# A decoder layer on one core: an 18th slot for batch 3's group norm, routing later in the slots, low splits of the weights earlier

## Chip, cores, metric

One core of a Trainium2 chip. The metric is the device time of one execution in microseconds (us). All arithmetic is on float32, some of the matmul operands are rounded to the chip's float32r.

## What is computed

`x` is 4 x 256 x 256, `ctx` 4 x 256 x 128. Three sublayers follow one another, each with its residual and a layer norm:

```
x = layernorm(x + retention(x))            # 16 heads of 16, decay mask gamma**(i-j), group norm per head, silu gate, wo
x = layernorm(x + ssm(ctx, gate=x))        # in_proj, conv of 4 taps, silu -> u; x_proj -> dt, B, C; softplus -> delta
                                           # state = state*exp(delta*A) + delta*u*B ; y = sum(state*C) + D*u ; y*silu(x)
x = layernorm(x + experts(x))              # 8 experts, top 2; W1, W3, W2 shared, low-rank A1 B1, A3 B3, A2 B2 per expert
```

The state space part has 256 channels and 16 states, and is a true recurrence along the 256 tokens. The softmax of the routing is over 8 logits of a token.

## The kernel before

Each of the four batches goes through the three sublayers. The kernel is written out by hand for each engine (PE, DVE, ACT, POOL, SP), with semaphores; `need(engine, name, b, n)` waits until the n-th event of this name in batch b. An engine does its instructions in the order in which they are written, so the order is the schedule.

It runs in three parts.

**Prelude and slots** (`first` of each engine, up to about 147.7 us). The retention of all four batches, together with the state space part and the routing of batch 0, is spread over `SLOTS = 17` slots. `turn(i)` (L80) gives the batch s and the quarter r of slot i: `(i + 2) // 4, (i + 2) % 4`. The quarters of a batch hold: r = 2, `values(s, 0)` and scores; r = 3, `chunk_state`; r = 0 of the next, `values(s, 1)`, the gate projection and `attention_out(s - 1)`; r = 1, group statistics and `group_mean`; r = 2, `group_var`; r = 3, `group_scale`, `norm_lin` (ACT), `gated` and `bias` (POOL). Slot 12 is (3, 2), slot 13 (3, 3), slot 14 (4, 0), slot 15 (4, 1) and slot 16 (4, 2), so for batch 3 the steps of r = 3 fall outside, into the first batch stage. `FIRST_UNITS` says in which slots the 16 scan units of batch 0 run. `HIGH_ACT` and `LOW_POOL` say in which slots the four expert weights are split in a high part (ACT, `split_high`, L848) and a low one (POOL, `split_low`, L579); a weight w has four pieces c. In slots 11 to 16 stand what batch 0 needs before its expert part: the transposition of x2, `logits`, the routing on DVE (`route`, parts 0 and 1), `route_rows` (RT), the masks spread over partitions (MK, MD), the expert inputs A1 and A3 and their masking (`masked_inputs`, `am_high`, `input_lows`, `second_masks`), and for batch 1 the input of its state space part: `context`, `conv_input`, `conv`, `conv_tanh`, `conv_gate` (which gives u), `low_rank` (PE, and a copy to `dbl` on ACT, L769), `step_size` (DT on PE), `softplus_exp`, `softplus_log`, `step_small`, `step_sum` and `inputs` (POOL, L559).

**Batch stages** (`stage(b, b - 1, b + 1)` for b = 1, 2, 3). The expert part of batch b - 1 runs in 14 steps n (`MAIN`), and among them the state space part of batch b: each of its 16 units is decay (ACT, L732), drive (POOL, `drive_unit`, L572), scan (DVE, L1576), product with C (DVE, L1584) and a transposing sum into `acc` (PE, `add_states`). `SCANS[n]` and `SUMS[n]` say which units belong to step n. Scans of even units are held in PSUM bank gen1, of odd ones in `ret`. `z_gate` (DVE) and `token_z` (PE) prepare the gate of the state space output. At the end of the stage the routing of batch b and the input of batch b + 1 are prepared. In the first stage there stand, besides, what is left of batch 3's retention: `norm_lin(3)`, `group_scale(3)` at n = 1, `gated(3)` and `bias(3)` at n = 2, `attention_out(3)` at n = 3, the residual sum and statistics on DVE (`attended`) at n = 4, and its norm on ACT at n = 5.

**The last stage** does the expert part of batch 3 alone.

PSUM banks: the short matmul results go in turn through banks 2, 3, 4, 0, 1 (`bank_of`); after the last scores, banks are given out by name (`OWN_BANK`, `LATE_BANK`). A matmul waits until the earlier user of its bank has been read (`gen_use`, `emptied`). The retention output of batch s is in `rets[s % 2]`, that is `ret` and the bank `a2p1`.

SP issues the loads in order, and each wait holds up what is behind it: after the load of the last B3 piece come the wait for the gate of batch 0, tokens of batch 2, the feed-forward weights, a wait for the gate of batch 1, tokens of batch 3, then weight 2 (`second_projection(2)`, which waits for four low splits), and from then on `spread(b)`: it writes `dbl` (B and C of all tokens) to memory and loads it back broadcast over the partitions, two states at a time.

## Time and profile before

| | us |
|---|---|
| median of 3 runs | 438.93 (438.08 to 443.56) |
| the profiled execution | 438.93 |
| its span, first to last instruction | 437.1 |
| PE busy | 368.7 (84%) |
| DVE busy | 309.6 (71%) |
| POOL busy | 217.5 (50%) |
| ACT busy | 186.3 (43%) |

Lines of a timeline give start, duration, engine, line, operation, tiles (out<-in) with shapes and count, and in brackets how long the engine was idle before and what ended that. The durations of merged lines run from the first start to the last end. L1060 is the line of a helper through which nearly all matmuls go, so they are told apart by their tiles. A window's line gives its bounds and length, the busy us (and instructions) of PE, PE's weight loads, DVE, ACT and POOL, the granted clock of PE as a share of its upper level, and the DMA share and GB/s.

### The profile page before, as it was taken

Reading aid. Unit: us, or ns where it says so; the run is one execution under the profiler, and the core shown is the slowest. Engines: PE = TensorE matmul, PEld = TensorE weight load, DVE = VectorE, ACT = ScalarE, POOL = GpSimd, SP = SyncE. Lnnn points to the kernel's source line nnn. Section 1 sums busy time; section 2 is a strip of 40 time slices with the busy share of each in tenths; the row PEclk is TensorE's granted clock in tenths of the full one; section 3 lists DMA queues with packets and bytes.
Section 4 is the critical chain, followed back from the end, with each engine's and each line's share of the span. In section 5 each row is a group of like instructions: output and inputs, shape, how many; then the busy total and the mean of one; then the engine's idle time right before and its main releaser. Section 6 shows DMA issues by size and latency. Waiting matters only on the chain.

```text
span 437.1 us, 6996 instructions
## 1 busy us (share of the span) xinstructions
PE 368.7 (84%) x2476; PEld 316.3 (72%) x2476; DVE 309.6 (71%) x631; ACT 186.3 (43%) x444; POOL 217.5 (50%) x223
## 2 busy tenths in 40 slices
PE   3767678669697886999989799998979999999993
PEld 2545456557565775899878688987768898899982
DVE  5476987794687599698567999856799965552223
ACT  2584534534244863452265555226555421331110
POOL 6066874967428459283045666304666631242030
PEclk9968988898686969799999999999999999999998
DMA  6491631011010232120120332011033200000000
GB/s 206 171 372 56 216 123 25 24 31 79 1 36 21 80 98 96 49 84 1 30 71 25 121 97 75 0 40 62 24 121 97 73 0 1 1 25 1 0 1 24
DMA packets 13490, 29.12 MB, mean 67 GB/s; under 512 B 1928, under 2 KB 3216, under 8 KB 13200
## 3 DMA queue, kind: packets, MB, share of 16 engines
q1 hardware_dynamic: 11584, 25.27, 17.1%
q10 hardware_dynamic: 1872, 3.41, 2.6%
q8 instruction: 20, 0.33, 0.3%
q14 instruction: 14, 0.11, 0.1%
HBM read 27.49 MB, written 1.18 MB: 66 GB/s over the span
## 4 chain that ended last, share of the span: by engine, by line
PE 47%; DVE 23%; issue 12%; POOL 8%; ACT 7%; DMA 1%; SPq 1%; DVEq 0%; POOLq 0%; ACTq 0%
PE xf L1060 20%; PE a2p L1060 10%; PE gen L1060 8%; PE ret L1060 5%; DVE gen L1576 4%; PE acc L1060 4%; DVE ret L1576 3%; DVE ring L1642 3%; POOL wsplit L579 2%; DVE sc L1593 2%; DVE ring L1584 2%; DVE fth L1821 2%; DMA wattn_sb<-in_wattn 1%; POOL ring L572 1%; ACT L789 1%
## 5 line engine op out<-in xcount | busy, mean ns | idle before, releaser
L1060 PE MATMUL xf<-am,wsplit 128*128 128x256 f32 x672 | 95.1, 292 | 0.5
L1060 PEld LDWEIGHTS xf<-am,wsplit 128*128 128x128 f32 x672 | 86.6, 193 | 2.7 <-DVE work L1832 1.6
L572 POOL TENSOR_TENSOR ring<-decay,brow 128x512 f32<-128x512 f32 x48 | 60.8, 1283 | 17.6 <-PE acc L1060 16.9
L683 POOL TENSOR_TENSOR work<-work,ratioT 128x256 f32<-128x256 f32 x28 | 21.7, 773 | 92.2 <-DVE work L1832 84.9
L1060 PE MATMUL a2p<-work,wff_sb 128*128 128x256 f32 x224 | 58.5, 384 | 0.5 <-POOL work L683 0.5
L1821 DVE SCALAR_TENSOR_TENSOR fth<-fth,xf 128x256 f32<-128x256 f32 x56 | 23.3, 416 | 44.6 <-ACT fth L1000 44.4
L1000 ACT ACTIVATE fth<-xf 128x256 f32<-128x256 f32 x56 | 21.1, 376 | 76.6 <-PE xf L1060 74.7
L1060 PE MATMUL acc<-ident,ring 128*128 128x128 f32 x256 | 38.7, 285 | 14.2 <-DVE ring L1584 10.2
L1060 PE MATMUL xf<-x2s,wsplit 128*128 128x256 f32 x336 | 49.7, 298 | 0.2
L1060 PEld LDWEIGHTS acc<-ident,ring 128*128 128x128 f32 x256 | 30.6, 146 | 24.1 <-DVE ring L1584 13.3
L1060 PEld LDWEIGHTS xf<-x2s,wsplit 128*128 128x128 f32 x336 | 44.0, 194 | 1.8 <-DVE work L1832 0.7
L1060 PEld LDWEIGHTS a2p<-work,wff_sb 128*128 128x128 f32 x224 | 39.8, 192 | 4.5 <-POOL work L683 0.9
L1576 DVE TENSOR_TENSOR_SCAN gen<-gen,ring 128x512 f32<-128x512 f32 x24 | 29.4, 1225 | 5.5 <-POOL ring L572 3.1
L572 POOL TENSOR_TENSOR ring<-xpad,brow 128x512 f32<-128x512 f32 x16 | 20.7, 1300 | 24.1 <-DVE xpad L1667 16.9
L1576 DVE TENSOR_TENSOR_SCAN ret<-ret,ring 128x512 f32<-128x512 f32 x24 | 29.4, 1225 | 0.1
L732 ACT ACTIVATE decay<-dt_w,nega 128x255 f32<-128x255 f32 x32 | 14.3, 498 | 27.4 <-DVE ring L1642 27.4
L1642 DVE TENSOR_TENSOR_SCAN ring<-decay,ring 128x512 f32<-128x512 f32 x16 | 25.0, 1564 | 0.0
L1832 DVE TENSOR_TENSOR work<-fth,xf 128x256 f32<-128x256 f32 x56 | 23.6, 421 | 1.9
L610 POOL TENSOR_TENSOR ring<-ring,am 128x512 f32<-128x512 f32 x13 | 20.6, 1584 | 3.3 <-DVE ring L1642 3.3
L1060 PE MATMUL gen<-xT_sb,wattn_sb 128*128 128x256 f32 x40 | 14.7, 530 | 7.9 <-DMA wattn_sb<-in_wattn 3.2
L602 POOL TENSOR_TENSOR rs<-ve,mhalf 128x2 f32<-128x2 f32 x12 | 8.7, 729 | 24.3 <-DVE ve L1629 24.3
L1584 DVE TENSOR_TENSOR ring<-gen,crow 128x512 f32<-128x512 f32 x24 | 16.6, 692 | 2.9 <-DVE gen L1576 0.5
(308 smaller groups left out, 741.2 us busy)
## 6 DMA issues: line engine op xcount, KB each, us to landing
brow<-bc_dram SPq DMA_DIRECT2D x26, 256.0 KB, 3.5
crow<-bc_dram SPq DMA_DIRECT2D x24, 256.0 KB, 3.3
work<-in_wsp SPq DMA_DIRECT2D x3, 896.0 KB, 9.0
wff_sb<-in_wff SPq DMA_DIRECT2D x2, 896.0 KB, 7.8
am<-bc_dram SPq DMA_DIRECT2D x1, 1536.0 KB, 9.9
brow<-bc_dram ACTq DMA_DIRECT2D x6, 256.0 KB, 3.7
wattn_sb<-in_wattn SPq DMA_DIRECT2D x1, 1280.0 KB, 5.6
xT_sb<-in_xT SPq DMA_DIRECT2D x4, 256.0 KB, 3.7
```

The costliest lines, as they stand in the source:

```text
L572: pool.tensor_tensor(ring[:, i % RING], du_of(b)[:, j].unsqueeze(1).broadcast_to([P, UN, S]), brow[:, c % 2], ALU.mult).then_inc(sem["driv ...
L579: pool.tensor_tensor(wflat[:, 1, w, cs], raw_block(w, c), wflat[:, 0, w, cs], ALU.subtract).then_inc(sem["w_low"], 1)
L610: pool.tensor_tensor(unit, unit, first_c[:, c * UN:(c + 1) * UN], ALU.mult).then_inc(sem["out_ready"], 1)
L683: pool.tensor_tensor(xs[:, n % 4], fq[:, m % 2], ratioT[:], ALU.mult).then_inc(sem["xs_ready"], 1)
L732: act.activation(to[:, n, 1:], delta_of(b)[:, j, 1:], ACT.Exp, scale=nega[:, j, s_:s_ + 1]).then_inc(sem["decay_ready"], 1)
L1000: act.activation(fth[:, n % 2], xf[XF_BANK[n]][:, 0], ACT.Tanh, scale=0.5).then_inc(sem["th_ready"], 1)
L1060: return pe.matmul(o, l, r, skip_group_check=True, **kw)
L1576: dve.tensor_tensor_scan(bank_, bank_, flat(ring[:, i % RING]), 0.0, ALU.mult, ALU.add).then_inc(sem["state_ready"], 1)
L1584: dve.tensor_tensor(ring[:, i % RING], decay_of(b, i), crow[:, c % 2], ALU.mult).then_inc(sem["out_dve"], 1)
L1642: dve.tensor_tensor_scan(flat(unit), flat(decay[:, i % 2]), flat(unit), 0.0, ALU.mult, ALU.add).then_inc(sem["state_ready"], 1)
L1821: dve.scalar_tensor_tensor(fs[:, n % 2], fth[:, n % 2], 1.0, o[:, 0], ALU.add, ALU.mult).then_inc(sem["s_ready"], 1)
L1832: dve.tensor_tensor(product, fs[:, n % 2], o[:, 1], ALU.mult).then_inc(sem["q3_ready"], 1)
```

## The change

- There are 18 slots. The steps of r = 3 for batch 3 (`group_scale`, `norm_lin`, `gated`, `bias`) stand in slot 17, and `attended(2)` on ACT in slot 16. In the first stage `attention_out(3)` is at n = 2, its sum at n = 3 and its norm at n = 4.
- `z_gate` goes from n = 2 to n = 3 in all stages.
- Routing in the slots: `route` part 1 goes on DVE behind scores, gate and group variance of slot 12; RT, MK and MD go from slot 12 to 13, MK and MD behind `low_rank`; DT, RW and the two `base` sums go to slot 15; on ACT `weighed`, `conv_tanh`, `routed`, `spread`, `am_high(2, 3)`, the `dbl` copy (behind `am_high`), softplus and the first decays are each a slot later; `masked_inputs` of A3 and `second_masks` a slot later.
- Low splits stand one in each slot from before slot 0 (two there) to slot 5 and from 8 to 15, high splits of weight 2 in slots 9 to 12; SP loads weight 2 right behind weight 3.
- The two retention banks are swapped: odd batches use `ret`. `decays(1, 1)` waits for `norm_lin(3)` in place of `norm_lin(2)`, PE's shrink at n = 2 of the first stage no longer for `norm_lin(3)`.
- In the stages `low_rank(nb)` stands on PE ahead of the down products of n = 12.

```diff
-SLOTS = 17
+SLOTS = 18
...
-        uses += {9: [("Z", 0)], 11: [("LG", 0), ("IN", 1)], 12: [("A1", 0), ("RT", 0), ("A3", 0), ("MK", 0), ("MD", 0)],
-                 13: [("DBL", 1)], 14: [("DT", 1), ("RW", 0)]}.get(i, [])
+        uses += {9: [("Z", 0)], 11: [("LG", 0), ("IN", 1)], 12: [("A1", 0), ("A3", 0)],
+                 13: [("RT", 0), ("DBL", 1), ("MK", 0), ("MD", 0)], 15: [("DT", 1), ("RW", 0)]}.get(i, [])
...
-LATE_BANK = {"VAR": 2, "RT": 3, "MK": 4, "MD": 3, "KV": 0, "DBL": 1, "GATE": 0, "OUT": 1, "MEAN": 0, "DT": 0}
+LATE_BANK = {"VAR": 2, "KV": 3, "RT": 4, "DBL": 3, "MK": 0, "MD": 1, "GATE": 4, "OUT": 1, "MEAN": 0, "DT": 0}
...
-HIGH_ACT = {..., 8: (3, 3), 11: (2, 0), 12: (2, 1), 13: (2, 2), 14: (2, 3)}
-LOW_POOL = {7: ((0, 0), (0, 1)), 8: ((0, 2), (0, 3)), 9: ((1, 0), (1, 1)), 10: ((1, 2), (1, 3), (3, 0)), 11: ((3, 1), (3, 2), (3, 3)),
-            12: ((2, 0),), 13: ((2, 1),), 14: ((2, 2),), 15: ((2, 3),)}
+HIGH_ACT = {..., 8: (3, 3), 9: (2, 0), 10: (2, 1), 11: (2, 2), 12: (2, 3)}
+LOW_POOL = {0: (0, 2), 1: (0, 3), 2: (1, 0), 3: (1, 1), 4: (1, 2), 5: (1, 3),
+            8: (3, 0), 9: (3, 1), 10: (3, 2), 11: (3, 3), 12: (2, 0), 13: (2, 1), 14: (2, 2), 15: (2, 3)}
...
-        rets = [ret, a2p[1]]
+        rets = [a2p[1], ret]
...
SP:
             second_projection(3)
+            second_projection(2)
             sp.wait_ge(sem["gen_filled"], FILLED["GATE", 0])
...
             tokens(3)
-            second_projection(2)
...
POOL, slots:
                 bias(0)
+                split_low(0, 0)
+                split_low(0, 1)
...
-                    if i == 14:
+                    if i == 15:
                         second_masks(b)
-                    if i == 15:
                         inputs(nb)
                         drive_unit(nb, 0)
                         drive_unit(nb, 1)
+                    if i == 17:
+                        bias(B - 1)
...
POOL, stage:
-                    if n == 2 and fb == 0:
-                        gated(B - 1)
-                        bias(B - 1)
-                    if n == 5 and fb == 0:
+                    if n == 4 and fb == 0:
                         root(B - 1, ve1, rs1, "r1_ready", 7, "r1_pow")
...
ACT, slots:
-                    if r == 2 and 1 < s < B:
+                    if r == 2 and s > 1:
                         attended(s - 2)
...
+                    if i == 12:
                         weighed(b)
-                    if i == 12:
                         act.wait_ge(sem["w_low"], 3 * PER_W)
                         conv_input(nb)
+                    if i == 13:
+                        conv_tanh(nb)
                         routed(b)
-                        conv_tanh(nb)
                         spread(b)
-                    if i == 13:
                         am_high(b, (0, 1))
+                    if i == 14:
+                        am_high(b, (2, 3))
                         low_rank(nb)
-                        am_high(b, (2, 3))
-                    if i == 14:
+                    if i == 15:
                         softplus_exp(nb)
                         softplus_log(nb)
-                    if i == 15:
+                    if i == 16:
                         ratios(b)
                         decays(nb, 0)
                         start_y(nb)
+                    if i == 17:
                         decays(nb, 1)
...
ACT, stage:
-                    if n == 0 and fb == 0:
-                        attended(B - 2)
-                    if n == 1 and fb == 0:
-                        norm_lin(B - 1)
-                    if n == 5 and fb == 0:
+                    if n == 4 and fb == 0:
                         attended(B - 1)
...
PE, slots:
                     if i == 12:
                         expert_inputs(b, "A1", A1)
+                        expert_inputs(b, "A3", A3)
+                    if i == 13:
                         route_rows(b)
-                        expert_inputs(b, "A3", A3)
+                        low_rank(nb)
                         spread_rows(b, "MK", 0)
                         spread_rows(b, "MD", 1)
-                    if i == 13:
-                        low_rank(nb)
-                    if i == 14:
+                    if i == 15:
                         step_size(nb)
                         spread_rows(b, "RW", 2)
                         base(b, 1)
-                    if i == 15:
                         base(b, 0)
...
PE, stage:
-                if n == 2 and fb == 0:
-                    need(pe, "ro_lin", B - 1, 2)
...
-                        if n == 3 and fb == 0:
+                        if n == 2 and fb == 0:
                             attention_out(B - 1)
...
                         logits(b)
+                        if nb is not None:
+                            low_rank(nb)
                     for m in sums.get(n, ()):
                         down(fb, m)
-                    if nb is not None and n == 12:
-                        low_rank(nb)
...
DVE, slots:
-                    if i == 12:
-                        route(b, 1)
                     if r == 1 and s <= B:
                         group_stats(s - 1)
...
                     if i == 12:
+                        route(b, 1)
                         conv(nb)
                     if i == 13:
                         conv_gate(nb)
                         masked_inputs(b, (0, 1))
+                        input_lows(b)
+                    if i == 14:
                         masked_inputs(b, (2, 3))
-                        input_lows(b)
...
DVE, stage:
-                    if n == 1 and fb == 0:
-                        group_scale(B - 1)
+                    if n == 3 and fb == 0:
+                        attended(B - 1)
                     if n == 4 and fb == 0:
-                        attended(B - 1)
-                    if n == 5 and fb == 0:
                         norm_shift(B - 1, mv1, rs1, nm1, "r1_pow", "r1_shift")
-                    if n == 2 and b is not None:
+                    if n == 3 and b is not None:
                         z_gate(b)
```

## Rows read from the trace of the kernel before

**Rows 1.** Windows: the slots, then the three batch stages.

```profile
30.00:147.70 117.70, 89.80 (x700) 69.52 (x699) 89.56 (x181) 51.17 (x112) 77.44 (x62) 0.85 0.22 73
147.70:233.30 85.60, 75.97 (x476) 67.94 (x474) 65.65 (x129) 41.38 (x104) 42.34 (x40) 0.92 0.19 58
233.30:309.30 76.00, 70.20 (x467) 61.87 (x466) 62.38 (x121) 37.71 (x96) 37.94 (x37) 1.00 0.18 60
309.30:385.00 75.70, 70.80 (x484) 63.67 (x484) 57.55 (x117) 31.26 (x83) 36.57 (x36) 1.00 0.14 43
```

**Rows 2.** Timeline of POOL in the slots.

```profile
94.81 2.21 POOL L579 TENSOR_TENSOR wsplit<-work,wsplit 128x448 fp32r<-128x448 f32 x2
...
137.30 3.44 POOL L625 TENSOR_TENSOR am<-dmask,am 128x512 fp32r<-128x512 f32 x2
...
149.81 1.79 POOL L559 TENSOR_TENSOR decay<-decay,u 128x512 f32<-128x512 f32 x1 [2.84 <-DVE decay L1557]
151.68 2.49 POOL L572 TENSOR_TENSOR ring<-decay,brow 128x512 f32<-128x512 f32 x2
```

**Rows 3.** Timeline of DVE in slot 8.

```profile
90.76 2.14 DVE L1642 TENSOR_TENSOR_SCAN ring<-decay,ring 128x512 f32<-128x512 f32 x1
...
94.88 1.07 DVE L1772 TENSOR_TENSOR gscale<-grs,vec_sb 128x2 f32<-128x2 f32 x1
```

**Rows 4.** Timeline of DVE in slots 12 and 13.

```profile
120.72 0.16 DVE L1900 TENSOR_REDUCE top<-le 128x2 f32<-128x16 f32 x1
...
124.38 1.29 DVE L1593 TENSOR_TENSOR sc<-xf,dmask 128x512 f32<-128x512 f32 x2 [1.24 <-PE gen L1060]
...
132.25 1.78 DVE L1522 SCALAR_TENSOR_TENSOR u<-ring,cv 128x512 f32<-128x512 f32 x1
```

**Rows 5.** Timeline of ACT in slots 12 to 14.

```profile
129.62 0.63 ACT L751 ACTIVATE ring<-cv 128x512 f32<-128x512 f32 x1 [2.08 <-DVE cv L1516]
...
136.11 0.38 ACT L769 ACTIVATE dbl<-gen 40x256 f32<-40x256 f32 x1 [0.22 <-PE gen L1060]
...
141.39 0.84 ACT L796 ACTIVATE fth<-gen,bgh 128x256 f32<-128x256 f32 x2 [3.87 <-PE gen L1060]
```

**Rows 6.** Timeline of PE in slots 12 to 14.

```profile
128.99 0.73 PE L1060 MATMUL xf<-rtT,spreadw 18*128 18x256 f32 x4
...
134.17 1.90 PE L1060 MATMUL gen<-u,wssm_sb 128*40 128x256 f32 x4 [2.30 <-DVE u L1522]
...
143.01 1.13 PE L1060 MATMUL gen<-dbl,wdt_sb 8*128 8x256 f32 x4
```

**Rows 7.** Timeline of SP: the first broadcast for batch 1.

```profile
140.03 0.33 SPq L469 DMA_DIRECT2D brow<-bc_dram  x1
```

**Rows 8.** DMA issues of the page: count, KB each, median us to landing.

```profile
brow<-bc_dram SPq DMA_DIRECT2D x26, 256.0 KB, 3.5
```

**Rows 9.** Timeline of DVE in the first and the second batch stage.

```profile
153.04 1.23 DVE L1576 TENSOR_TENSOR_SCAN gen<-gen,ring 128x512 f32<-128x512 f32 x1 [2.58 <-POOL ring L572]
...
169.08 0.69 DVE L1584 TENSOR_TENSOR ring<-ret,crow 128x512 f32<-128x512 f32 x1
...
182.91 1.23 DVE L1576 TENSOR_TENSOR_SCAN ret<-ret,ring 128x512 f32<-128x512 f32 x1
...
235.19 1.23 DVE L1576 TENSOR_TENSOR_SCAN gen<-gen,ring 128x512 f32<-128x512 f32 x1 [1.20 <-ACT gen L732]
...
259.75 1.22 DVE L1576 TENSOR_TENSOR_SCAN ret<-ret,ring 128x512 f32<-128x512 f32 x1
```

**Rows 10.** Timeline of PE in the first and the second batch stage.

```profile
175.73 1.12 PE L1289 MATMUL gen<-ident,q_sb 128*128 128x128 f32 x4 [4.48 <-DVE xn_sb L1783]
...
286.82 1.97 PE L1060 MATMUL ret<-wff_sb,sc 128*128 128x256 f32 x8
288.88 1.03 PE L1060 MATMUL gen<-u,wssm_sb 128*40 128x256 f32 x4
```

**Rows 11.** Timeline of DVE at the end of the second batch stage.

```profile
288.04 0.69 DVE L1522 SCALAR_TENSOR_TENSOR u<-vpad,cv 128x512 f32<-128x512 f32 x1
```

More of the change, by code:

```diff
@@ L161 @@
 XF_BANK = [(m + 1) % 2 for m, _ in MAIN]
-HIGH_ACT = {1: (1, 0), 2: (1, 1), 3: (1, 2), 4: (1, 3), 5: (3, 0), 6: (3, 1), 7: (3, 2), 8: (3, 3), 11: (2, 0), 12: (2, 1), 13: (2, 2), 14: (2, 3)}
-LOW_POOL = {7: ((0, 0), (0, 1)), 8: ((0, 2), (0, 3)), 9: ((1, 0), (1, 1)), 10: ((1, 2), (1, 3), (3, 0)), 11: ((3, 1), (3, 2), (3, 3)),
-            12: ((2, 0),), 13: ((2, 1),), 14: ((2, 2),), 15: ((2, 3),)}
+HIGH_ACT = {1: (1, 0), 2: (1, 1), 3: (1, 2), 4: (1, 3), 5: (3, 0), 6: (3, 1), 7: (3, 2), 8: (3, 3), 9: (2, 0), 10: (2, 1), 11: (2, 2), 12: (2, 3)}
+LOW_POOL = {0: (0, 2), 1: (0, 3), 2: (1, 0), 3: (1, 1), 4: (1, 2), 5: (1, 3),
+            8: (3, 0), 9: (3, 1), 10: (3, 2), 11: (3, 3), 12: (2, 0), 13: (2, 1), 14: (2, 2), 15: (2, 3)}
 HIGH_AT = {0: 0, 1: PER_W, 3: 2 * PER_W, 2: 3 * PER_W}
@@ L651, in first @@
                         bias(s - 1)
-                    for w, c in LOW_POOL.get(i, ()):
-                        split_low(w, c)
+                    if i in LOW_POOL:
+                        split_low(*LOW_POOL[i])
                     if i == 10:
                         root(b, ve, rs, "r2_ready", 9, "r2_pow")
-                    if i == 14:
+                    if i == 15:
                         second_masks(b)
-                    if i == 15:
                         inputs(nb)
@@ L724, in decays @@
                 elif b == 1:
-                    need(act, "ro_lin", B - 2, 2)
+                    need(act, "ro_lin", B - 1, 2)
                 else:
```

## The prediction

> **What bounds the kernel now.** I read three views in this order: the stretches between batches, the engines' timelines where one stretch is worse than its sisters, and the waits printed in them. The three batch stretches do nearly the same work, and last 85.6, 76.0 and 75.7 us; PE is busy in 89 to 94% of each [rows 1]. The reader should see two things: the first batch stage is 9.6 us longer than the second, and the slots before it (30 to 147.7) have no engine that is full (PE 89.8, DVE 89.6, POOL 77.4 of 117.7 us). There it is order and waits that cost, so each moved instruction is judged by what stands behind it in its queue. The profiled execution took 438.93 us, its span 437.1 and 1.8 around it; 438.93 is also the median of the runs, so the sum is made against it.
>
> **The early part (low splits of POOL, high splits of ACT, the weight load).** Eight of the 16 low splits leave slots 7 to 11 for the time before slot 6. A split takes about 1.1 us (2.21 for the two from 94.81), and while these ran, gscale took 1.07 us on DVE, where other small steps take 0.16; the scan at 90.76 took 2.14 beside POOL, where one of this size takes 1.23 in the later stages [rows 2 to 4, 9]. In slots 7 and 8 three splits fewer run, so nm, this scan and one of the two small steps of the group norm each lose about 0.9; PE, which waits for the scores that follow, gains less than the 2.7 in sum: I take -2.0 (0 to -2.7). At the new places POOL gets 8 x 1.13 = 9 us more, into a queue with 40 us of idle time in its stretch [rows 1]; where DVE is blocked by each as gscale was, it is 8 x 0.9 = 7.2. I take 0, nearer to the idle row, and keep 0 to 7. The load of weight 2 now waits on SP for the fourth low split; tokens and the feed-forward weights behind it waited for the gate of batch 0 until then anyway, and nothing reads weight 2 before slot 9: 0 (0 to 1, the tokens landing behind it). The high splits of ACT two slots earlier stand before waits of ACT: 0.
>
> By the page SBUF of the Trainium skill (Who interferes with whom), the port pair of VectorE and GpSimd is an exclusive lock that a tensor_tensor with both inputs in SBUF also takes, and is held for the whole instruction. The row of gscale agrees [rows 3]. By it every early split can block DVE once; that is the rival of contention below.
>
> **The drain of the slots, 12 to 16.** Here the change loses.
> - Route part 1 (12 small operations, from 120.72 to 123.14) now runs ahead of the scores, in time in which DVE has to wait for them anyway (it has 1.24 us of idle time left before 124.38) [rows 4]. It moves behind them and the gate, in front of the convolution, which starts its 2.4 us later (124.38 - 1.24 - 120.72). The tanh behind it on ACT also gets behind norm_lin, where before it went ahead (129.62) [rows 5]. So u, which ended at 134.03, ends at about 136.2: +2.2, a little under the 2.4 because POOL's gated, which stretched u to 1.78 us (0.69 in the later stages [rows 11]), now meets it for a shorter time.
> - low_rank on PE already waited 2.30 for u [rows 6]. The MK and MD rows, which went out at 128.99 before this wait (0.73 us), are put behind it, ahead of values(3, 1). Values, gate and attention_out, which followed back to back until DT at 143.01, end 2.2 + 0.9 = 3.1 later.
> - ACT copies dbl at 136.11 now; after the change this comes behind gate_tanh of batch 3 (141.39 now, 144.5 then), which takes 1.5, and two am_high copies (1.2): dbl is ready at 147.6. DT on PE and the write of B and C to memory wait for it. DT starts 4.6 later (143.01 to 147.6), and with it softplus and the last step of the step size, for which POOL waits until 149.81 now [rows 2]: 154.3 then. The broadcast of B is issued 3.9 after dbl (140.03) and lands 3.5 later [rows 7, 8]: 147.6 + 7.4 = 155.0, just ahead of its use at 155.6: 0 (0 to 2).
> - second_masks (3.44 for two, and 1.3) moves on POOL from 137.30, where POOL was free for it, to behind root(2), ahead of the input product. It ends at about 154.4, as the step size does: 0 (0 to 1).
> Together +4.6. All of it is on the path, since DVE waited 2.58 for POOL before the first scan of batch 1 [rows 9]. Its ends: 0, if the waits in between swallow it, and +7, with the margins named above gone.
>
> **Slot 17.** Now scan 0 of batch 1 runs at 153.04, right after POOL's first drive (two take 2.49 from 151.68) [rows 2], and the group norm of batch 3 comes later, inside the stage. After the change group_scale(3) stands ahead of scan 0 on DVE, and waits for the root, which stands behind both drives on POOL (0.7). So scan 0 pays drive 1 (1.25), the root (0.7) and three small steps (0.5) beyond drive 0, less what the lone product saves (1.79 to 1.3): +1.9 (0 to 3). Decay 1 waits for norm_lin(3) as ret is now its bank, but this hides behind scan 0. POOL's gated and bias then stand ahead of drive 2, which shifts about as far as the scans do. Scan 0 begins at 153.04 - 2.0 + 4.6 + 1.9 = 157.5.
>
> **The first stage.** From scan 0 to the next stage's it takes 235.19 - 153.04 = 82.1 us. Scan 9 comes 29.9 after scan 0 there and 24.6 in the second stage [rows 9]: 5.3 of the loss lie ahead of it. Of these the residual sum and statistics of batch 3 take 1.9 on DVE and stay. The rest is PE's wait of 4.48 before it could transpose z at 175.73 (the bank still held batch 3's attention output) [rows 10], after which POOL and DVE waited. The output, its sum and its norm now come one step earlier; but z_gate moves one step later, behind this sum. DVE's product with C of scan 5 ends 16.7 after scan 0 (169.77); sum and statistics 1.9 and z_gate 0.7 behind it bring z to 19.3, against 22.7 (175.73) now: -3.5 with what follows (0 to -6). What is late next is scan 9 behind the hidden values of step 5. The bank swap frees PE's shrink from norm_lin(3), which was done by then: 0. In the second and third stage the later z_gate costs nothing, as PE comes to z only a step after it.
>
> **low_rank ahead of the two down products.** Twice (stages 1 and 2) it is placed right behind the logits. But u comes at 288.04 + 0.69, because DVE first does five steps of routing on those logits; the two downs at 286.82 filled this time, and low_rank started at 288.88 without a wait to speak of [rows 10, 11]. After the change PE stands idle for 286.96 to 288.8, and pushes both downs and all behind them (A1, the last hidden, DT): 2 x 1.8 = +3.6 (0 to +3.6). low_rank itself comes no earlier. This is the step that I am surest of.
>
> **The sum.** -2.0 + 4.6 + 1.9 - 3.5 + 3.6 = +4.6, thus 443.5 us.
>
> **Rivals.**
> - B, the stage catches up. The waits in slots 12 to 15 swallow the drain (DVE waited 1.24 for scores, and PE 2.30 for u), and stage 1 becomes like its sisters but for one us. For it: stage 2 and 3 are alike within 0.3 us [rows 1]; against: u, dbl and DT each hang on one chain. -2.0 + 0 + 1.9 - 6.0 + 3.6 = -2.5: 436.4 us. Decides: whether values(3, 1), right behind low_rank's end of 136.1 now, starts by 134 or three us later.
> - C, contention. The early splits lock DVE out, 7.2 us by gscale's row, at places where DVE feeds the scores. With this the time is 443.5 + 7 = 450.5. Against: POOL also waited there, so the locks fall partly into idle time. By the skill's rule above this is what would come, were DVE never idle at the new places. It decides once more than one lock in four falls on the path (2 us), as 447.7 is then in reach.
> - D, the earlier attention output frees nothing: z stays late, because z_gate now stands behind the residual statistics, and the first stage gains nothing: 443.5 + 3.5 = 447.0.
>
> **Numbers.** Chances: A (443.5, own range 440 to 447) 0.50, B 0.20, C 0.15, D 0.15. The range that holds 8 in 10 leaves out half of C and what lies beyond B: 434 to 450. Below 430.1 (faster by over 2%, what a measurement here tells from no change) is only the tail of B: 0.06. Above 447.7 are C, near half of D and an edge of A: 0.20. The rest, 0.74.
>
> **What would show it.** Right: PE idle for about 1.8 us between logits and low_rank in both stages; dbl some 8 to 11 us after its old place; DVE waiting for the root grs ahead of scan 0; stage 1 3 to 4 us shorter from scan 0. Wrong: scan 0 at or before 153, or scans at 40 to 75 of 2 us where they were 1.2, or a first stage as long as before. The prediction falls if the time is under 438 or over 449.

## The result, and the profile after

The changed kernel takes 454.09 us (median of 4 runs, 452.89 to 455.02), the kernel before 439.02 beside it: ratio 1.0274, interval 1.0215 to 1.0335. It is slower by 12 us by the ratio and 15 by the medians, which is 4 above the upper end of the forecast's range. The profiled execution took 453.4 us, with a span of 451.6 (before 437.1) and a mean granted clock of 0.915 (before 0.934).

The windows of the kernel after, cut at the same events as [rows 1]:

```profile
30.00:155.70 125.70, 92.77 (x718) 73.87 (x718) 87.80 (x185) 51.42 (x113) 78.41 (x63) 0.82 0.21 68
155.70:241.40 85.70, 74.18 (x457) 65.48 (x455) 64.11 (x124) 40.63 (x103) 42.18 (x40) 0.92 0.18 58
241.40:324.00 82.60, 74.92 (x467) 64.82 (x466) 61.70 (x121) 38.27 (x96) 38.78 (x38) 0.94 0.18 56
324.00:399.70 75.70, 71.01 (x486) 63.92 (x486) 58.27 (x119) 30.52 (x83) 35.91 (x35) 1.00 0.12 43
```

The slots lost 8.0 us, the first stage nothing on balance, and the second stage, in which only low_rank (and z_gate) moved, 6.6 us. There PE is *busier* than before (74.9 against 70.2 us) at a lower clock (0.94 against 1.00): it did the same work at a slower pace. To give each step of the forecast its own stretch, the table cuts finer, at five events of the profiled executions (logits of batch 0, DT of batch 1, scan 0 of batch 1, logits of batch 1 and of batch 2):

| stretch, us | before | after | difference | forecast |
|---|---|---|---|---|
| start to logits 0 | 117.71 | 117.27 | -0.4 | -2.0 |
| logits 0 to DT | 25.30 | 30.47 | +5.2 | drain, +4.6 up to scan 0 |
| DT to scan 0 | 10.03 | 13.29 | +3.3 | slot 17, +1.9 |
| scan 0 to logits 1 | 57.01 | 53.75 | -3.3 | -3.5 |
| logits 1 to logits 2 | 75.96 | 79.55 | +3.6 | +1.8 |
| logits 2 to the end | 151.09 | 157.27 | +6.2 | +1.8 |
| span | 437.1 | 451.6 | +14.5 | +4.6 |

**The stages.** PE in the kernel after, timeline of the first and the second stage:

```profile
180.38 0.97 PE L1285 MATMUL gen<-ident,q_sb 128*128 128x128 f32 x4 [1.90 <-DVE q_sb L1784]
...
217.65 1.50 PE L1058 MATMUL gen<-u,wssm_sb 128*40 128x256 f32 x4 [1.92 <-DVE u L1517]
219.08 3.16 PE L1058 MATMUL ret<-wff_sb,sc 128*128 128x256 f32 x8
...
297.20 1.90 PE L1058 MATMUL gen<-u,wssm_sb 128*40 128x256 f32 x4 [1.92 <-DVE u L1517]
299.03 3.78 PE L1058 MATMUL ret<-wff_sb,sc 128*128 128x256 f32 x8
...
313.93 3.52 PE L1058 MATMUL gen<-kT,wff_sb 128*128 128x256 f32 x8
```

Against [rows 10], z waits 1.90 us in place of 4.48; that is 2.6 of the 3.3 us that the first stage gained. low_rank waits 1.92 us for u, twice, as forecast. What was not forecast stands behind the wait: low_rank takes 1.90 us where it took 1.03, the two downs 3.78 where they took 1.97, and 15 us later, behind another wait, A3 takes 3.52. The same instructions at nearly half their pace are a granted clock near half; the windows of the kernel after, around low_rank in either stage, say so:

```profile
214.00:220.00 6.00, 4.08 (x19) 2.83 (x18) 4.89 (x21) 1.50 (x4) 0.00 (x0) 0.84 0.00 1
220.00:226.00 6.00, 6.00 (x31) 5.25 (x30) 0.00 (x0) 0.00 (x0) 0.00 (x0) 0.88 0.52 139
...
294.00:300.00 6.00, 4.08 (x17) 2.56 (x16) 4.44 (x21) 1.16 (x4) 0.00 (x0) 0.71 0.00 0
300.00:306.00 6.00, 6.00 (x23) 5.00 (x22) 0.00 (x0) 0.00 (x0) 0.00 (x0) 0.72 0.55 156
```

**The drain.** PE in the kernel after, slots 13 to 15:

```profile
135.17 1.90 PE L1058 MATMUL xf<-u,wssm_sb 128*40 128x256 f32 x4 [5.31 <-DVE u L1517]
137.00 1.22 PE L1058 MATMUL gen<-rtT,spreadw 18*128 18x256 f32 x4
...
147.74 1.13 PE L1058 MATMUL gen<-dbl,wdt_sb 8*128 8x256 f32 x4 [2.00 <-DVE gavg L1751]
```

ACT's copy of dbl in the kernel after:

```profile
146.37 0.36 ACT L769 ACTIVATE dbl<-xf 40x256 f32<-40x256 f32 x1
```

DT starts at 147.74, and the forecast had 147.6, counted without the -2.0 of its early part; from the logits of batch 0 it moved by 5.2 us, where +4.6 was forecast. But the releaser is not ACT's dbl, which was ready at 146.7; it is DVE's gavg, which reads MEAN. DVE in the kernel after, slots 12 to 17:

```profile
123.86 1.29 DVE L1588 TENSOR_TENSOR sc<-xf,dmask 128x512 f32<-128x512 f32 x2 [3.49 <-PE gen L1058]
...
125.73 0.16 DVE L1893 TENSOR_REDUCE top<-le 128x2 f32<-128x16 f32 x1
...
133.68 1.34 DVE L1517 SCALAR_TENSOR_TENSOR u<-ring,cv 128x512 f32<-128x512 f32 x1
...
151.02 1.26 DVE L1540 TENSOR_SCALAR decay<-ring 128x512 f32<-128x512 f32 x1 [2.93 <-ACT ring L784]
152.32 1.66 DVE L1542 TENSOR_TENSOR decay<-ring,decay 128x512 f32<-128x512 f32 x1
...
160.56 0.16 DVE L1767 TENSOR_TENSOR gscale<-grs,vec_sb 128x2 f32<-128x2 f32 x1 [4.39 <-POOL grs L602]
```

POOL in the kernel after, slots 15 to 17:

```profile
149.45 2.54 POOL L625 TENSOR_TENSOR am<-dmask,am 128x512 fp32r<-128x512 f32 x2
151.94 1.48 POOL L627 TENSOR_TENSOR work<-work 128x512 f32<-128x512 f32 x1
155.50 1.80 POOL L559 TENSOR_TENSOR decay<-decay,u 128x512 f32<-128x512 f32 x1 [2.08 <-DVE decay L1552]
157.38 2.48 POOL L572 TENSOR_TENSOR ring<-decay,brow 128x512 f32<-128x512 f32 x2
159.82 0.70 POOL L602 TENSOR_TENSOR grs<-gvar,mhalf 128x2 f32<-128x2 f32 x1
```

The reader is to see three things. Route part 1 (125.73) left a hole of 3.49 us ahead of the scores, and u ends at 135.02, only 1.0 later than before [rows 4], or 1.4 later counted from the logits. second_masks now runs exactly where DVE works on the step size, and these two steps take 1.26 and 1.66 us; the two behind them, when POOL is done, take 0.69 each. And gscale waits for a root behind two drives, so scan 0 starts at 161.03 [rows 9 has 153.04].

### The profile page after: what moved, and what is told of

Its sections match the earlier page's. It is cut to its first block, busy times and chain, and to the rows that moved or that the text cites. A ratio compares the mean times of both kernels' runs of the same rounds, so it can differ in the third digit from the quotient of the medians.

```text
span 451.6 us, 6996 instructions
## 1 busy us (share of the span) xinstructions
PE 374.4 (83%) x2476; PEld 321.0 (71%) x2476; DVE 306.5 (68%) x631; ACT 185.8 (41%) x444; POOL 218.7 (48%) x223
## 4 chain that ended last, share of the span: by engine, by line
PE 41%; DVE 23%; issue 14%; POOL 12%; ACT 7%; DMA 1%; SPq 1%; POOLq 0%; DVEq 0%; ACTq 0%
PE xf L1058 18%; PE a2p L1058 7%; PE gen L1058 6%; PE ret L1058 5%; DVE gen L1571 4%; DVE ret L1571 4%; PE acc L1058 3%; POOL ring L572 3%; POOL wsplit L579 3%; DVE ring L1579 2%; POOL ring L610 2%; DVE fth L1816 2%; DMA wattn_sb<-in_wattn 1%; POOL xn_sb L596 1%; ACT L789 1%
## 5 line engine op out<-in xcount | busy, mean ns | idle before, releaser
L1058 PE MATMUL xf<-x2s,wsplit 128*128 128x256 f32 x336 | 50.9, 304 | 0.2
L1058 PEld LDWEIGHTS xf<-x2s,wsplit 128*128 128x128 f32 x336 | 45.4, 200 | 1.8 <-DVE work L1827 0.7
L610 POOL TENSOR_TENSOR ring<-ring,am 128x512 f32<-128x512 f32 x13 | 22.5, 1727 | 1.4 <-DVE ring L1637 1.4
L1058 PE MATMUL ret<-wff_sb,sc 128*128 128x256 f32 x64 | 19.8, 448 | 0.0
```

The lines of the kernel that those rows point to most:

```text
L610: pool.tensor_tensor(unit, unit, first_c[:, c * UN:(c + 1) * UN], ALU.mult).then_inc(sem["out_ready"], 1)
L1058: return pe.matmul(o, l, r, skip_group_check=True, **kw)
```

## The experiments

Each run is compared with the kernel before on the same chip; "L to S" is logits of batch 0 to scan 0 of batch 1 in its profile (35.33 us before, 43.76 after). Each run has one profile, and the clock differs between executions of the same code: in four other profiles in which this stretch is as in the kernel before (e2, e3, e4, e8) L to S is 35.17 to 35.41 us, but in e12, where it is the same too, 32.37, with a granted clock from 132 to 140 us of 1.00, where the kernel before has 0.58.

**low_rank, four places.** e1 is the kernel after, with low_rank behind the downs; e2 the kernel before, with it ahead; e3 the same between the two; e4 as e2, with DVE's conv_gate ahead of the first routing steps.

```diff
 e1 (to after)
-                        if nb is not None:
-                            low_rank(nb)
                     for m in sums.get(n, ()):
                         down(fb, m)
+                    if nb is not None and n == 12:
+                        low_rank(nb)
 e3 (to before)
-                    for m in sums.get(n, ()):
+                    for at, m in enumerate(sums.get(n, ())):
+                        if nb is not None and n == 12 and at == 1:
+                            low_rank(nb)
 e4 (to e2)
+                        if nb is not None:
+                            conv_gate(nb)
                         route(b, 0)
-                        if nb is not None:
-                            conv_gate(nb)
                         route(b, 1)
```

> The changed kernel with one part undone: in the stages low_rank stands again behind the down products. Theory K (clock): PE's idle 1.9 us ahead of low_rank let its granted clock fall to the lower level, and low_rank, both downs, A1 (and A3 in stage 2) ran at about half speed; this part then cost 3.4 + 4.7 + 1.6 = 9.7 us, and without it the kernel takes 453.4 - 9.7 = 443.7. Theory W (wait alone, as predicted): the part cost 2 x 1.8 = 3.6, and the time is about 450.

> The kernel before with this part alone: low_rank ahead of the downs. Theory K: 439 + 9 to 10 = 448 to 449, and a page whose downs of n = 12 take 3.2 to 3.8 us in place of 1.97. Theory W: 442.6, downs as before.

> The kernel before with low_rank between the two downs, so that one of them (0.9 us) fills half of the wait for u. Theory W: 2 x 0.9 = 1.8, thus 440.8. Theory K: 440.8 too if an idle time of 0.9 us leaves the clock up, and more (up to 448) if that is enough to let it fall. A cost near 0 would say that the path runs elsewhere.

> The kernel before with low_rank ahead of the downs, and with u computed on DVE ahead of the five routing steps on the logits, so that PE waits for it some 0.3 us instead of 1.9. The routing starts 0.7 later. Theories K and W both: the idle time was the cost, so 438 to 440, and the downs take 1.97. If the order itself (not the idle time) were the cost, 442 to 449.

| | us | ratio (interval) | wait ahead of low_rank |
|---|---|---|---|
| e1 | 445.76 | 1.0118 (1.0074 to 1.0162) | none |
| e2 | 444.05 | 1.0100 (1.0058 to 1.0142) | 1.92, twice |
| e3 | 440.84 | 1.0053 (1.0018 to 1.0089) | 0.95, twice |
| e4 | 439.71 | 0.9987 (0.9952 to 1.0022) | 0.42, twice |

On the kernel after, low_rank's place is worth 8.3 us by the medians, 6.8 by the two ratios (taken on different chips) and 9.0 in the two last stretches of the profiles; on the kernel before 4.5 by the medians (4.9 in those stretches). e2 thus came between its two theories (442.6 and 448), and so did e1 (443.7 and 450). The cost goes with the wait. e2's PE, first and second stage:

```profile
212.10 1.03 PE L1060 MATMUL gen<-u,wssm_sb 128*40 128x256 f32 x4 [1.92 <-DVE u L1522]
213.06 1.99 PE L1060 MATMUL ret<-wff_sb,sc 128*128 128x256 f32 x8
...
289.80 1.90 PE L1060 MATMUL gen<-u,wssm_sb 128*40 128x256 f32 x4 [1.92 <-DVE u L1522]
291.62 2.56 PE L1060 MATMUL ret<-wff_sb,sc 128*128 128x256 f32 x8
```

e2's windows at the same two places:

```profile
208.00:214.00 6.00, 4.08 (x25) 3.24 (x24) 5.09 (x22) 1.72 (x5) 0.00 (x0) 1.00 0.00 1
...
286.00:292.00 6.00, 4.08 (x19) 2.63 (x19) 5.04 (x22) 1.39 (x4) 0.00 (x0) 0.78 0.01 3
```

The same wait of 1.92 us, after the same work: once the clock stays at its upper level and the wait costs its own length (stage 1 of e2, +1.7 us), once it falls and costs 3.2. In the kernel after it fell both times. With a wait of 0.95 (e3) or 0.42 (e4, e12) it stayed up at both places, and in all 16 profiles without the wait of 1.92 the two downs keep their pace at both places (1.97 to 1.99 us together, 1.11 and 1.13 apart in e3). So the edit costs its wait and, when the clock falls, about as much again or more.

How often it falls differs between executions: of the 21 of the kernel after, five took 448.1 to 450.0 us at a mean granted clock of 0.923 to 0.930, the others 452.7 to 456.6 at 0.912 to 0.920. And the slow A3 of the kernel after need not belong to low_rank's wait. Ahead of A3 PE waits 1.19 us in the kernel before too, and e8, in which low_rank stands where it always stood, has the same fall behind it:

```profile
295.30 0.50 PE L1060 MATMUL gen<-rtT,spreadw 18*128 18x256 f32 x2 [1.19 <-ACT work L977]
295.73 3.62 PE L1060 MATMUL gen<-kT,wff_sb 128*128 128x256 f32 x8
```

A3 took 1.99 us at this place in the kernel before, and 3.68 in e7. So of the 9.0 us in the stretches up to 1.5 may be A3's own.

**The early splits.** e5 is the kernel before with the early part alone; e6 is e1 with the early part undone.

```diff
 e5 (to before), e6 the reverse (to e1)
-LOW_POOL = {7: ((0, 0), (0, 1)), 8: ((0, 2), (0, 3)), ...
+LOW_POOL = {0: (0, 2), 1: (0, 3), 2: (1, 0), 3: (1, 1), 4: (1, 2), 5: (1, 3), 8: (3, 0), ...
...
 HIGH_ACT, second_projection(2), split_low(0, 0), split_low(0, 1) as in the change
```

> The kernel before with the early part alone: low splits and high splits at the changed places, weight 2 loaded behind weight 3. Theory P (as predicted): the locks fall into idle time and slots 7 and 8 gain, so 437 to 439. Theory C (contention): splits lock DVE out in slots 0 to 5, 441 to 446. Theory N (nothing, as the changed kernel's trace reads: its slot 11 begins 0.4 earlier): 438.5 to 439.5.

> The changed kernel with low_rank behind the downs and with the early part undone as well. What is left is the drain, slot 17 and the first stage. Measured so far with the early part: 445.8. Theory N: the same within 1 us. Theory C: 3 us or more less, 440 to 443.

e5: 439.40 us, 1.0025 (0.9989 to 1.0061). e6: 446.18 us, 1.0151 (1.0053 to 1.0249), not to be told from e1. The part is worth nothing that can be measured, either way. The profile of e5 shows a gain and a loss. MEAN goes out on PE in slots 7 and 11; in the kernel before:

```profile
85.66 0.28 PE L1060 MATMUL a2p<-gmv,headavg 128*128 128x4 f32 x2
...
117.43 0.42 PE L1060 MATMUL gen<-gmv,headavg 128*128 128x4 f32 x2
```

and in e5:

```profile
86.62 0.43 PE L1062 MATMUL a2p<-gmv,headavg 128*128 128x4 f32 x2
...
116.89 0.43 PE L1062 MATMUL gen<-gmv,headavg 128*128 128x4 f32 x2
```

Between the two, where the splits were taken out, e5 needs 30.27 us in place of 31.77: 1.5 of the 2.0 that were forecast. Ahead of them, where the splits were put, it is 1.0 later. The scatter between executions is as large as this, but it points the same way: the first of the two MEANs comes at 84.6 at the earliest in the eight profiles without the early part, and at 86.4 in the ten with it. Whether that loss is DVE locked out by the splits or PE's clock, no run isolates.

In slot 8 DVE is freed as forecast: the scan of 2.14 us and gscale of 1.07 [rows 3] now take 1.22 and 0.15. Slot 8 of e5, DVE:

```profile
91.84 1.29 DVE L1595 TENSOR_TENSOR sc<-xf,dmask 128x512 f32<-128x512 f32 x2 [2.34 <-PE gen L1062]
93.05 1.22 DVE L1644 TENSOR_TENSOR_SCAN ring<-decay,ring 128x512 f32<-128x512 f32 x1
97.77 0.15 DVE L1774 TENSOR_TENSOR gscale<-grs,vec_sb 128x2 f32<-128x2 f32 x1
```

But sc now waits 2.34 us for scores: the values and each group of scores of this slot take 1.93 and 0.64 us in e5 and in the kernel after, where they took 1.08 and 0.38. That is PE's clock, and it does not go with the early part alone: in e1, which has the early part, the same groups take 1.08 and 0.38, and in e12, which has not, 1.93 and 0.64. Windows from 84 to 92 us of the kernel before, of e5, of e1 and of e12, in this order:

```profile
84.00:92.00 8.00, 6.94 (x73) 5.69 (x73) 5.83 (x12) 2.47 (x5) 7.82 (x7) 0.91 0.15 34
84.00:92.00 8.00, 7.15 (x59) 5.34 (x58) 3.44 (x11) 2.47 (x5) 5.43 (x5) 0.52 0.14 35
84.00:92.00 8.00, 5.70 (x70) 4.65 (x71) 6.82 (x18) 2.39 (x6) 7.14 (x7) 1.00 0.00 0
84.00:92.00 8.00, 7.08 (x54) 5.78 (x58) 5.22 (x12) 2.47 (x5) 8.00 (x7) 0.50 0.00 0
```

What made the clock fall there, no run isolates.

**Slot 17 and the first stage.** e7 is the kernel before with both; e8 the kernel before with one line moved: the residual sum of batch 3 on DVE at n = 3, z_gate left at n = 2.

```diff
 e7 (to before): SLOTS = 18, POOL's bias(3) in slot 17, and the first-stage moves of the change on PE, ACT, DVE and POOL
 e8 (to before)
                     if n == 1 and fb == 0:
                         group_scale(B - 1)
-                    if n == 4 and fb == 0:
+                    if n == 3 and fb == 0:
                         attended(B - 1)
```

> The kernel before with slot 17 and the reordered first stage alone (bank assignment, drain and splits as before). As predicted: +1.9 ahead of scan 0 and -3.5 in the stage, 437.5. If the first stage gained nothing (rival D): 441. If slot 17 hides and the stage gains 3.3 as read from the changed kernel: 436.

> The kernel before with one step moved: the residual sum and statistics of batch 3 on DVE at n = 3 in place of 4, everything else as it was. If PE's wait of 4.5 us ahead of z is what made the first stage long, z is ready 3 to 4 us earlier: 435 to 436. If the stage is bound by DVE's sum and statistics wherever they stand: 438 to 439.

e7: 438.65 us, 0.9994 (0.9950 to 1.0038). DT to scan 0 is 12.30 us (+2.3), scan 0 to the next logits 54.17 (-2.8), so the two cancel. e8: 435.61 us, 0.9972 (0.9936 to 1.0009), not separable from no change by its time; its span is 433.0, and the first stage is what it claimed, 53.07 us (-3.9). PE's wait before z is gone altogether, in e8:

```profile
169.12 1.04 PE L1060 MATMUL acc<-ident,ring 128*128 128x128 f32 x8
170.00 0.60 PE L1289 MATMUL gen<-ident,q_sb 128*128 128x128 f32 x4
```

In e7, as in the kernel after, 1.90 us of it are left (on q_sb, which z_gate writes). The moves around the sum buy nothing that the sum's move alone doesn't.

**The drain, one move at a time.** All are the kernel after with low_rank behind the downs (e1: 445.8 us, L to S 43.98), and one or more moves undone.

```diff
 e9 (to e1), POOL
-                    if i == 15:
+                    if i == 14:
                         second_masks(b)
+                    if i == 15:
                         inputs(nb)
 e10 (to e1), ACT
                         am_high(b, (0, 1))
+                        low_rank(nb)
                     if i == 14:
                         am_high(b, (2, 3))
-                        low_rank(nb)
 e11: e9 + e10, and DVE's route(b, 1) at the head of slot 12 again
 e13: e10 with "DT": 1 in LATE_BANK
 e14: e10 with step_size(nb) on PE, and ("DT", 1) in the order of the banks, in slot 14
 e15: e14 without e10's move
 e16: e11 with e14's move, and am_high(b, (2, 3)) in slot 13
```

> The kernel after with low_rank behind the two down products again (445.8 us, 6.7 above the kernel before, in an earlier run) and second_masks one slot earlier on POOL, in slot 14. Theory (the drain's loss between DT and scan 0 is second_masks, which now runs beside step_small and holds DVE's small steps): the two step_small operations fall from 1.26 and 1.66 us back to some 0.4 and 0.7, DT to scan 0 from 13.3 to about 12.3 us, the time by 1.0: 444.7. Rival (second_masks only fills time in which POOL waits for the step size, the long steps come of something else): step_small stays over 1.2 us, DT to scan 0 at 13.3, 445.8.

> The kernel after with low_rank behind the two down products again and ScalarE's dbl copy ahead of gate_tanh(3) and the last two am_high copies (end of slot 13). Theory (the copy's place on ScalarE costs the last 2.0 us of the drain): DT starts right behind MEAN, PE's 2.0 us wait ahead of it is gone, logits of batch 0 to DT falls from 30.6 to 28.6 us, the time to 443.8. Rival (gate_tanh and the copies that now come behind it are late instead, and GATE's chain moves by as much): DT does not move, or MEAN comes 1 us later, 30.6 to 29.6 us, 445 or over.

> The kernel after with low_rank behind the two down products again, and the three moves in the drain undone that the forecast named, at once: route part 1 ahead of the last scores, the dbl copy ahead of gate_tanh(3), second_masks in slot 14. Left of the drain are the MK and MD rows behind low_rank on PE, step_size one slot later and the banks. Theory (three places on three engines make the drain's loss): logits of batch 0 to DT 25.3 + 0.9 = 26 to 27 us, DT to scan 0 12.3, the time 6.7 - 5 above the kernel before: 440.5 to 442. Rival (the MK and MD rows behind low_rank are what moves the last values, gate and output of attention): logits to DT stays over 28 us, 443.5 or over.

> The kernel after with low_rank behind the two down products again, the dbl copy early on ScalarE (as in e10), and DT in bank 1 (that of OUT) in place of bank 0 (that of MEAN). Its place on PE, behind MEAN, stays. Theory (DT waited 2.00 us for DVE to read MEAN out of bank 0): OUT's bank is read by the add some 0.8 us after OUT's end, so PE's wait ahead of DT falls from 2.0 to 0.3 to 0.8 us, logits of batch 0 to DT from 30.5 to 29.1 us, the time by 1.3 to some 444. Rival (the wait is for dbl or for something else in DVE's queue): DT still 2.0 us behind MEAN, 445.3.

> The kernel after with low_rank behind the two downs again, the dbl copy early, and DT ahead of MEAN (slot 14) on PE and in the order of the banks. Theory: DT starts right behind OUT, 28.2 us after the logits of batch 0 in place of 30.5; softplus on ScalarE and the step size follow 2.3 us earlier, second_masks on POOL then meets DVE's first step at another place; scan 0 2 us earlier, the time 443.2 to 444. Rival (the group norm behind MEAN is then late, and slot 17 has DVE wait for its root ahead of scan 0): scan 0 gains under 1 us, 444.7 or over.

> As e14, but with the dbl copy where the kernel after has it, behind gate_tanh(3) and the last two am_high copies on ScalarE. Theory of the forecast, in its second place: the copy ends about 1.3 us after OUT does (146.37 + 0.36 against 145.4 in the kernel after), so DT waits 1.3 us for it and gains 1.0 of the 2.3 us over e1; 444.5. Rival (the copy is never late): DT as in e14.

> e14 with second_masks in slot 14 behind am_high copies that are in slot 13 again, and route part 1 ahead of the scores. Left of the change in the drain are the MK and MD rows behind low_rank, RW and the first base product one slot later, and the banks. Theory: logits of batch 0 to DT 25.3 + 0.9 (rows) + 0.5 (u) = 26.7 us; DT to scan 0 as in the run with slot 17 alone, 12.3; scan 0 to the next logits 53.8; the time 438.7 + 1.5 = 440. Rival (the rows behind low_rank, or the banks, cost more than their own 0.9): logits to DT 28 or over, 441.5 or over.

| | us | ratio (interval) | logits 0 to DT | DT to scan 0 | L to S | wait ahead of DT |
|---|---|---|---|---|---|---|
| e9 masks | 445.14 | 1.0177 (1.0124 to 1.0231) | 31.46 | 12.32 | 43.78 | 3.00 gavg |
| e10 dbl | 445.34 | 1.0175 (1.0133 to 1.0216) | 32.15 | 13.30 | 45.45 | 2.00 gavg |
| e11 masks, dbl, route | 442.87 | 1.0102 (1.0078 to 1.0127) | 30.76 | 12.32 | 43.08 | 3.01 gavg |
| e13 dbl, DT's bank | 445.52 | 1.0169 (1.0116 to 1.0222) | 29.08 | 14.37 | 43.45 | 0.66 xn_sb |
| e14 dbl, DT ahead | 446.22 | 1.0182 (1.0128 to 1.0237) | 28.28 | 15.48 | 43.76 | none |
| e15 DT ahead | 445.35 | 1.0200 (1.0077 to 1.0323) | 28.45 | 14.24 | 42.69 | 1.26 dbl |
| e16 all four | 440.90 | 1.0053 (1.0022 to 1.0083) | 27.57 | 12.26 | 39.83 | none |

e10 decides against the forecast's cause. With dbl ready well ahead, DT waits exactly as long. (Its profile is the longest of its four executions, 449.76 us against a median of 445.34, so its stretches are not to be compared closely.) PE in e10:

```profile
152.85 1.12 PE L1058 MATMUL gen<-dbl,wdt_sb 8*128 8x256 f32 x4 [2.00 <-DVE gavg L1751]
```

PE in e13, where DT has another bank at the same place:

```profile
147.25 1.13 PE L1058 MATMUL gen<-dbl,wdt_sb 8*128 8x256 f32 x4 [0.66 <-DVE xn_sb L1778]
```

DT had come behind MEAN and shares its bank 0, which DVE reads only after the residual sum and the statistics. With another bank the wait falls from 2.00 to 0.66, as expected. (e10's L to S is 1.5 us longer than e1's for another reason: its scores of slot 12 took 0.64 us each for 0.38, and its gate projection 3.47 for 2.93, at a lower clock.) dbl is what would have been late next: in e15, with DT ahead of MEAN and the copy late, PE waits 1.26 us for it:

```profile
147.51 1.10 PE L1058 MATMUL gen<-dbl,wdt_sb 8*128 8x256 f32 x4 [1.26 <-ACT dbl L769]
```

Yet e13 and e14 gain nothing and e15 little, and this is the second finding. DT comes 1.6 to 2.4 us earlier and DVE's step size meets second_masks more fully; in e14 and e15 MEAN, now behind DT in bank 0, waits 1.66 us in its turn. DVE in e13:

```profile
150.54 1.37 DVE L1540 TENSOR_SCALAR decay<-ring 128x512 f32<-128x512 f32 x1 [1.59 <-ACT ring L784]
151.94 1.68 DVE L1542 TENSOR_TENSOR decay<-ring,decay 128x512 f32<-128x512 f32 x1
153.65 1.66 DVE L1549 TENSOR_TENSOR decay<-decay,yT 128x512 f32<-128x512 f32 x1
```

Three steps that take 0.43, 0.69 and 0.69 us alone take 4.7 together. The masks in slot 14 alone (e9) take DT to scan 0 from 13.30 to 12.32 us, as expected, and lose most of it again ahead of DT, because am_high(2, 3), on which they wait, comes behind gate_tanh(3), and they then meet the group norm of which DT waits for one step (3.00 us). Only with am_high back in slot 13 too (e16) do they run clear of DVE's chain. POOL in e16:

```profile
142.46 2.53 POOL L625 TENSOR_TENSOR am<-dmask,am 128x512 fp32r<-128x512 f32 x2 [4.38 <-ACT am L831]
```

DVE in e16:

```profile
150.01 0.42 DVE L1541 TENSOR_SCALAR decay<-ring 128x512 f32<-128x512 f32 x1
150.47 0.69 DVE L1543 TENSOR_TENSOR decay<-ring,decay 128x512 f32<-128x512 f32 x1
```

Against e1's 43.98, L to S moved by -0.2 (e9), +1.5 (e10), -0.5 (e13), -0.2 (e14) and -1.3 (e15) with one or two moves undone, by -0.9 with three (e11), and by -4.15 with all (e16). The expectations of e11 (440.5 to 442 us), e13 (444) and e14 (443.2 to 444) were missed, each on the long side. Route part 1 alone was not tried. What is left in e16 against e7 (37.68) is 2.15 us: 1.2 are the MK and MD rows behind low_rank (values(3, 1) starts 19.54 us after the logits, 18.29 before), and 1.0 is the longer gate projection (3.49 us against 2.50), at a granted clock of 0.55 from 140 to 144.5.

**Both gains together.** e12 is the kernel before with e8's and e4's edits.

> The kernel before with the residual sum of batch 3 one step earlier on DVE (n = 3), and low_rank ahead of the two down products with DVE's gate of the convolution ahead of its first routing steps. Theory (each edit keeps its own worth: -3 to -4 us in the first stage, 0 to -0.5 at the two low_ranks): span 432.5 to 433.5, time 434.5 to 436, ratio 0.99 to 0.995, faster than both kernels. Rival (u first delays the routing, which the earlier sum has now made the path): over 437, ratio 0.997 or more.

436.84 us (median of 12 runs), 0.9945 (0.9913 to 0.9977): faster than both kernels, by 2.4 us of the kernel before. Its median lies 0.8 above the expectation, its ratio within. In its profile scan 0 to the next logits is 54.58 us, 2.4 less than before. Its logits of batch 0 come 2.8 us later and its L to S is 3.0 shorter; no edit of e12 touches either, and they cancel.

## Why the prediction was wrong

The direction was right and the size was not: +4.6 us forecast, +14.5 in the profile. By its steps:

- **low_rank ahead of two down products: the failed step.** "2 x 1.8 = +3.6", the step the forecast was surest of, with +3.6 as its upper end. The mechanism is right to the row (idle 1.92 us, twice, on u, behind the routing steps). The term was mis-sized: 9.8 us by the table of stretches, of which e1 gives 6.8 to 9.0 back. The forecast priced the wait and not what it does to the clock behind it. By the stretches that is 6.2 of the 9.9 us by which the sum missed, by e1 3 to 5; up to 1.5 of it may be A3's own fall of the clock.
- **The drain: +4.6 forecast.** e1 and e6 against e7 give 43.98 and 43.78 against 37.68 us, +6.2. u was forecast 2.2 later and came 1.4 later, counted from the logits; MK and MD behind low_rank, 0.9, are 1.2 in e16. DT's move, +4.6 forecast and +5.2 measured from the logits, was near by luck, as its cause was wrong: dbl was ready at 146.7, 1 us sooner than forecast, and what held DT was MEAN's bank (e10, e13). The forecast had not taken "one slot later" of step_size as a move behind MEAN. second_masks, priced at 0 on POOL, costs DVE 1.8 us in its two steps, of which 1.0 reaches scan 0 (13.30 against 12.32 us from DT, e1 and e9). The forecast looked only at what it does to POOL's own queue, though it had read the same contention in [rows 3].
- **Slot 17: +1.9.** +2.3 in e7, through the root and drive 1, as worked out.
- **The first stage: -3.5.** -3.3 in the kernel after, -2.8 in e7. Right, with z_gate behind the sum as the thing that is late next; rival D is refuted, as z's wait fell from 4.48 to 1.90.
- **The early part: -2.0.** -0.4, and 1.0025 (0.9989 to 1.0061) alone. The gain was nearly right, 1.5 between slots 7 and 11 in e5; the term put at 0 was not, as 1.0 was lost ahead of slot 7. Rival C, +7 by locks at the new places, did not come at its size; whether the 1.0 is a part of it stays open. Its sentence that a lock in four (2 us) brings 447.7 in reach does not add up either: 443.5 + 2 is 445.5.
- **Rival B** (the stage catches up) is refuted by scan 0 at 161.03; values(3, 1), its own test, started at 138.15 in place of 136.00.

The prediction said that it falls above 449, and it fell. Its misses were of three kinds: a wait priced at its length (low_rank), a wait put down to the wrong releaser (DT), and an overlap priced on one of its two engines (second_masks).

## What to carry to other kernels

Price a new wait of TensorE at its length and again at the lower clock for the work behind it, and take the second as the upper end; here 1.92 us cost between 1.7 and 5.7, the slow A3 included. When a step moves, ask for every result bank it uses who reads the user ahead of it, and for every GpSimd instruction which VectorE instructions it will now meet. Undoing one move of a tangled set may show nothing (here one or two gave 1.3 us at best, and all 4.2), so test a set from both ends: one alone, and all but one.

## What the hardware showed

- The same wait has two outcomes. After 1.92 us without work the granted clock stayed at its upper level (2.4 GHz) once in four times; in the others it fell, and the window around it had 0.71 to 0.84, a mix of both levels. The page "TensorE: Matmul & The Clock Gate" of the Trainium skill (Part 1: The HAM clock gate) says that the level follows how busy PE has lately been, by a watch that runs freely of the kernel; the two outcomes in e2 agree with that. Behind the waits of 0.95 and 0.42 us it stayed up at these places (e3, e4, e12: six times of six); but ahead of A3 it fell behind a wait of 1.19 us in the kernel after, e4, e7 and e8 (A3 3.5 to 3.7 us against 1.99), which is four times of the 36 that this wait occurs in the first two stages of the 18 profiles. What decides was not found.
- VectorE beside GpSimd: 0.43 to 1.26 us for a tensor_scalar and 0.69 to 1.66 for a tensor_tensor. The page "SBUF — State Buffer" of the Trainium skill (Who interferes with whom) says that the port pair that the two share is an exclusive lock; it counts a tensor_scalar among those that can take it in a two-port mode, and has a tensor_tensor with both inputs in SBUF contend with GpSimd's reads. The rows at 151.02 (tensor_scalar) and 152.32 (tensor_tensor) agree.
